# An LSTM bias written into the gate banks by ScalarE instead of added by TensorE products

**Trace summary.** How to read it: one execution, slowest core, us unless ns; L and a number is a source line. 1 busy time by engine, 2 the same in 40 slices (tenths; PEclk the granted TensorE clock), 3 DMA queues, 4 the chain that set the end, 5 groups by cost and what they waited for, 6 DMA issues and landing times. The chain is left out here.

```text
span 2887.1 us, 40550 instructions
## 1 busy us (share of the span) xinstructions
PE 2647.2 (92%) x11024; PEld 1993.2 (69%) x11024; DVE 2414.8 (84%) x3395; ACT 2089.0 (72%) x3107; POOL 534.8 (19%) x634
## 2 busy tenths in 40 slices
PE   4669999999999999999899999999999999987993
PEld 3557777777777777777677777777777777764662
DVE  4589999999999999998899999999999999962444
ACT  2488888888888888888688777778777778742331
POOL 3400000000000000000222222222122222223552
PEclk9889999999999999999999999999999999998996
DMA  9135555555556555555465555555655555612334
GB/s 246 42 83 139 138 138 138 138 138 138 138 138 137 136 137 136 134 136 135 99 142 133 140 125 122 123 137 134 140 127 122 122 133 134 140 59 69 120 119 135
DMA packets 107491, 371.10 MB, mean 129 GB/s; under 512 B 24512, under 2 KB 58304, under 8 KB 74560
## 3 DMA queue, kind: packets, MB, share of 16 engines
q1 hardware_dynamic: 91392, 320.35, 48.9%
q0 software_dynamic: 13824, 46.15, 4.1%
q10 hardware_dynamic: 2240, 4.20, 0.5%
HBM read 315.76 MB, written 54.85 MB: 128 GB/s over the span
## 5 line engine op out<-in xcount | busy, mean ns | idle before, releaser
L909 PE MATMUL ps_o<-wh,turnd 128*128 128x257 f32 x8192 | 1857.7, 381 | 37.2 <-DVE turnd L756 26.9
L909 PEld LDWEIGHTS ps_o<-wh,turnd 128*128 128x128 f32 x8192 | 1535.6, 190 | 320.0 <-issue 60.3
L617 ACT ACTIVATE ex<-raw,small 128x512 f32<-128x512 f32 x1024 | 678.1, 710 | 327.0 <-DVE small L742 327.0
L749 DVE TENSOR_TENSOR raw<-ex,raw 128x1024 f32<-128x1024 f32 x512 | 645.7, 1281 | 123.9 <-ACT raw L621 118.2
L621 ACT ACTIVATE raw<-raw,small 128x512 f32<-128x512 f32 x1024 | 676.2, 708 | 0.0
L719 DVE CUSTOM_DVE_ANT_0 raw<-t_sb,raw 128x2048 f32<-128x2048 f32 x256 | 604.1, 2361 | 44.4 <-ACT raw L607 37.7
L756 DVE STREAM_TRANSPOSE turnd<-raw 128x2048 f32<-128x2048 f32 x256 | 589.8, 2304 | 2.5 <-PE ps_o L909 2.5
L607 ACT ACTIVATE raw<-raw,small 128x2048 f32<-128x2048 f32 x256 | 503.7, 1992 | 112.4 <-DMA raw<-adj 96.4
L538 POOL TENSOR_TENSOR small<-small 128x1 f32<-128x1 f32 x64 | 44.2, 691 | 1098.3 <-DVE small L798 1098.3
L931 PE MATMUL ps_g<-wih,xnT 128*128 128x512 f32 x512 | 242.1, 595 | 0.0
L940 PE MATMUL ps_g<-whh,hT 128*128 128x512 f32 x512 | 230.2, 592 | 1.2 <-ACT xp L638 1.2
(11 more groups left out here) (174 smaller groups left out, 1960.8 us busy)
## 6 DMA issues: line engine op xcount, KB each, us to landing
raw<-adj SPq DMA_DIRECT2D x1024, 256.0 KB, 9.5
xp_dram<-xp POOLq DMA_DIRECT2D x64, 512.0 KB, 2.9
raw<-xp_dram SPq DMA_DIRECT2D x32, 512.0 KB, 3.5
wh<-x SPq DMA_DIRECT2D x32, 256.0 KB, 11.2
x_in<-x SPq DMA_DIRECT2D x64, 128.0 KB, 6.8
x_dram<-x POOLq DMA_DIRECT2D x64, 128.0 KB, 2.3
out<-wh SPq DMA_DIRECT2D x8, 1024.0 KB, 7.8
base_dram<-base POOLq DMA_DIRECT2D x32, 128.0 KB, 2.0
```

The costliest lines, as they stand in the source:

```text
L617: nc.scalar.activation(ex[:, h, g % 2, :], raw[:, u, g, c * W:(c + 1) * W], ACT.Exp, bias=BOUND1[u][:, g:g + 1], scale=1.0)
L749: v.tensor_tensor(both, ex[:, h, :, :], both, ALU.max).then_inc(merged, 1)
L909: last = nc.tensor.matmul(ps_o[u][:, 0:D + 1], turnd[:, c % 2, b * P:(b + 1) * P], wh[:, c * BQ + b, 0:D + 1], start=c == 0 and b == 0, st ...
```

**Old kernel.**

| | before |
|---|---|
| median of 3 runs | 2886.6 us |
| profiled execution, its own time | 2888.69 us |
| span of the profiled execution | 2887.1 us |
| TensorE matmuls (PE), busy | 2647.2 us, 92% |
| VectorE (DVE), busy | 2414.8 us, 84% |
| ScalarE (ACT), busy | 2089.0 us, 72% |
| GpSimd (POOL), busy | 534.8 us, 19% |
| granted TensorE clock, mean | 0.976 of full speed |

**Reference program.**

```python
# x [8192, 256], adj [8192, 8192] of zeros and ones
h = layernorm(x)
Wh = h @ W                                        # graph attention
e = leaky_relu(Wh @ a[:256] + (Wh @ a[256:]).T, 0.2)
e = where(adj > 0, e, -9e15)
x = x + elu(softmax(e, axis=1) @ Wh)

xp = layernorm(x) @ W_ih.T + b_ih + b_hh          # LSTM over the 8192 rows
# per step t:
gates = xp[t] + h @ W_hh.T
i, f, g, o = split(gates, 4)
c = sigmoid(f) * c + sigmoid(i) * tanh(g)
h = sigmoid(o) * tanh(c)
# then logits of h pick which h enter a prefix and a suffix sum:
out = x + 2 * h + prefix(picked h) * fw + suffix(picked h) * bw
```

**Patch.** ScalarE copies the bias, now kept in fp32 in all partitions, into both gate banks, once ahead of the first round and then in every round behind the gates' tanh (`seed_gates`). The input product then adds onto it, without a product that opens the banks. VectorE no longer splits the bias into bf16 pieces. Two small matmuls touch the banks once at the start. The gates' tanh is written into `xp`, the buffer of the stored projection, so it waits for that store, and the next projection's copy waits for the state made from the gates.

```diff
-        bias = sb("bias", [P, G4], BF16)
+        bias = sb("bias", [P, G4])
         xp = sb("xp", [P, G4])
-        gates = sb("gates", [P, G4])
+        gates = xp
...
# setup, VectorE
-                follow(v.tensor_tensor(gates[:, :], gates[:, :], xp[:, :], ALU.add), 1)
-                v.tensor_scalar(gates[:, 0:2 * D], gates[:, 0:2 * D], 0.5, None, ALU.mult)
-                follow(v.tensor_scalar(gates[:, 3 * D:G4], gates[:, 3 * D:G4], 0.5, None, ALU.mult), 2)
-
-                follow(v.tensor_copy(pieces, gates[:, :]), 3)
-                v.tensor_scalar(xp[:, :], pieces, ident[:, 0:1], None, ALU.mult)
-                follow(v.tensor_tensor(gates[:, :], gates[:, :], pieces, ALU.subtract), 4)
-                follow(v.tensor_copy(pieces, gates[:, :]), 5)
-                v.scalar_tensor_tensor(out=xp[:, :], in0=pieces, scalar=ident[:, 1:2], in1=xp[:, :], op0=ALU.mult, op1=ALU.add)
-                follow(v.tensor_tensor(gates[:, :], gates[:, :], pieces, ALU.subtract), 6)
-                follow(v.tensor_copy(pieces, gates[:, :]), 7)
-                v.scalar_tensor_tensor(out=bias[:, :], in0=pieces, scalar=ident[:, 2:3], in1=xp[:, :], op0=ALU.mult, op1=ALU.add)
+                follow(v.tensor_tensor(bias[:, :], bias[:, :], xp[:, :], ALU.add), 1)
+                v.tensor_scalar(bias[:, 0:2 * D], bias[:, 0:2 * D], 0.5, None, ALU.mult)
+                v.tensor_scalar(bias[:, 3 * D:G4], bias[:, 3 * D:G4], 0.5, None, ALU.mult)
...
# rounds, ScalarE
                 def inputs(m):
                     act.wait_ge(in_stored, at(m, 16, 0))
+                    act.wait_ge(h_ready, at(m, 1, 0))
                     act.wait_ge(in_mm, at(m, 1, 1))
                     nc.scalar.copy(xp[:, :], ps_gg[:, :]).then_inc(in_ready, 1)
 
                 def gate_values(m):
+                    act.wait_ge(in_stored, at(m, 16, 16))
                     act.wait_ge(rec_mm, at(m, 1, 1))
                     nc.scalar.activation(gates[:, :], ps_gg[:, :], ACT.Tanh).then_inc(gate_act, 1)
+
+                def seed_gates(m):
+                    if m is not None:
+                        act.wait_ge(gate_act, at(m, 1, 2))
+                    nc.scalar.copy(ps_gg[:, :], bias[:, :]).then_inc(seeded, 1)
...
                     if more >= 1:
                         exponentials(n + 1, 1 - u, 1, 0)
                     if prev:
+                        seed_gates(m)
                         cell_out(m)
                     if more >= 1:
                         exponentials(n + 1, 1 - u, 1, 1)
...
                 mask(1, 1, 0)
+                act.wait_ge(touched, 1)
+                seed_gates(None)
...
# rounds, TensorE
                     if h == 0:
                         pe.wait_ge(xnT_ready, at(m, 1, 1))
-                        pe.wait_ge(gate_act, at(m, 1, 1))
-                    nc.tensor.matmul(ps_g[h], ones_b[:, :], bias[:, h * HALF:(h + 1) * HALF], start=True, stop=False)
+                        pe.wait_ge(seeded, at(m, 1, 1))
                     for k in range(KD):
-                        last = nc.tensor.matmul(ps_g[h], xnT[:, k, :], wih[:, k, h * HALF:(h + 1) * HALF], start=False, stop=k == KD - 1)
+                        last = nc.tensor.matmul(ps_g[h], xnT[:, k, :], wih[:, k, h * HALF:(h + 1) * HALF], start=False, stop=k == KD - 1,
+                                                skip_group_check=True)
...
+                for h in range(2):
+                    last = nc.tensor.matmul(ps_g[h], ident[:, :], wih[:, h, 0:HALF], start=True, stop=True)
+                last.then_inc(touched, 1)
                 top_across(0)
```

More of the change, by code:

```diff
@@ L118, in adj_ffn_kernel @@
         spread = sb("spread", [P, SETS, SETS])
-        ones_b = sb("ones_b", [P, P], BF16)
         flag = sb("flag", [P, 2], I32)
@@ L162, in adj_ffn_kernel @@
         st_out = w1[:, :].rearrange("p (a b) -> p a b", a=2)
-        pieces = other[:, 3072:3072 + G4 // 2].bitcast(BF16)
         BACK = 4
@@ L223, in _ @@
                 act.dma_start(whh[:, :, :], w_hh_t.rearrange("(k p) g -> p k g", p=P)).then_inc(row_loaded, 16)
-                act.dma_start(gates[:, :], b_ih.rearrange("(o g) -> o g", o=1).to_broadcast([P, G4])).then_inc(row_loaded, 16)
+                act.dma_start(bias[:, :], b_ih.rearrange("(o g) -> o g", o=1).to_broadcast([P, G4])).then_inc(row_loaded, 16)
                 act.dma_start(xp[:, :], b_hh.rearrange("(o g) -> o g", o=1).to_broadcast([P, G4])).then_inc(row_loaded, 16)
@@ L229, in _ @@
                 act.dma_start(wl[:, :, :], w_lin_t.rearrange("(k p) g -> p k g", p=P)).then_inc(row_loaded, 16)
-                act.wait_ge(consts, 8)
+                act.wait_ge(consts, 7)
                 nc.scalar.activation(BOUND1[0][:, 0:1], MHALF, ACT.Tanh)
@@ L261, in _ @@
                 nc.gpsimd.memset(BIG, 1e30).then_inc(consts, 1)
-                nc.gpsimd.memset(ones_b[:, :], 1.0).then_inc(consts, 1)
                 nc.gpsimd.memset(wh[:, :, D:D + 1], 1.0).then_inc(consts, 1)
-                pool.wait_ge(consts, 7)
+                pool.wait_ge(consts, 6)
                 nc.gpsimd.affine_select(out=ident[:, :], in_=ident[:, :], compare_op=ALU.is_equal, fill=0.0,
@@ L384, in _ @@
             def _(pe):
-                pe.wait_ge(consts, 8)
+                pe.wait_ge(consts, 7)
                 pe.wait_ge(w_loaded, 32)
@@ L438, in adj_ffn_kernel @@
         rec_mm, gate_act = sem("rec_mm"), sem("gate_act")
+        seeded, touched = sem("seeded"), sem("touched")
         cell, cell_act, h_ready = sem("cell"), sem("cell_act"), sem("h_ready")
```

**Outcome.** The edit cost 1.7% of the run time.

| | before | after |
|---|---|---|
| median | 2885.93 us (4 runs) | 2934.07 us (4 runs, 2932.63 to 2935.38) |
| ratio after / before, 95% interval | | 1.0167 (1.0149 to 1.0184) |
| span of the profiled execution | 2887.1 us | 2933.8 us |
| PE busy | 2647.2 us | 2639.3 us |
| DVE busy | 2414.8 us | 2384.8 us |

The kernel became 48.1 us slower. The page after has these groups of ScalarE and VectorE (count | busy, mean ns of one | idle before, releaser); the third answers the copy in the earlier trace rows, and the product with `ones_b` of the earlier trace rows is gone.

What follows compares the result with a forecast made beforehand. The prediction took a loop of VectorE and ScalarE, not TensorE, to bound the adjacency rounds. From 2886.6 us it added 59 (rounds) and 3 (last round), took off 6 (setup), giving 2942.6; it predicted 2942 us, range 2915 to 2956.

Steps and rivals of the forecast that it cites:

- the direction: Whole kernel: slower by over 0.2%, chance 0.89; within 0.2%, 0.04; faster by over 0.2%, 0.07.
- the mechanism: Adjacency rounds: the copy ahead of the cell's tanh delays last exponentials, mask and VectorE's guard by nearly the whole pass.
- the setup: Before the first guard: VectorE loses 7.9 us of bias splitting; 6 us counted off, as a load may end last.
- the last round: Last round, without exponentials between: the shared buffer's wait for the store may cost 3 us.
- What bounds the rounds: Adjacency stage: VectorE and ScalarE pace the rounds, not TensorE; freed TensorE time, some 0.4 us per round, turns idle.
- The size of the pass: ScalarE's added 128x1024 copy in each round: 0.95 us when queued behind other work, an estimate.
- 62 rounds of the same price: Adjacency rounds: the guard comes later by nearly the whole pass, 62 rounds times 0.95 us, +59 us.

**Why the time rose, and where the prediction was off.**

The prediction forecast 2942 us (2915 to 2956) and the kernel took 2934.07 us. It had the direction and, for the warm-up rounds, the mechanism. In the main rounds another engine had a part in the round's length that it left out, and the terms for the setup and the last round were mis-sized.

**What bounds the rounds.** The prediction said that VectorE and ScalarE pace the adjacency rounds, and that TensorE doesn't in spite of its 92% busy time. This held. With the two bias products taken out of the old kernel and nothing else changed, it took 2885.25 us against 2886.03 us. The Trainium skill, "Trainium Kernel Development and Optimization", Performance Expectations, calls matmul busy time a bad metric of how close a kernel is to its roofline, as matmuls are pipelined; here two products per round could be taken from an engine with 92% of busy time, and nothing was gained. What told it apart was the list of waits: in 2150 us VectorE waited for TensorE twice, 2.3 us in all, and for ScalarE's mask in 57 rounds. (The prediction counted one of the two, the 0.5 us; the other, 1.8 us, came in the first main round and changes nothing in the argument.)

**The main cause.** ScalarE works in one unbroken stretch from the score bounds to the mask that VectorE's next guard waits for. The copy of the bias stands in this stretch, ahead of the cell's tanh, and holds ScalarE for 0.94 us; everything behind it, the last exponentials, the third merge, the mask and the guard, comes later by that, and the kernel took 48.1 us more. Moved behind the copy of the turned state, where ScalarE waited for `adj` anyway, the same copy cost nothing: the kernel took 2880.34 us, 5.7 us under the old one and 53.7 us under the changed one. Made twice in its old place, it cost another 65.3 us. The shared buffer alone changed nothing (2885.27 us against 2886.03 us).

**The size of the pass.** 0.95 us was forecast and 0.94 us measured in the warm-up rounds (36.52 to 37.46 us). The Trainium skill, "ScalarE: Activation LUTs", What ACT_TABLE_LOAD costs, gives an ACTIVATE with immediate scale and bias 186 ns + 0.833 ns for each element, and an overlap of 93 ns back to back; an estimate by it is 0.946 us from start to start for 1024 elements, and 1.039 us for the length. The trace agrees for this copy in the first, 0.94 us until the next instruction; its length was 1.005 us.

**The step that failed: 62 rounds of the same price.** The prediction let the guard come later by nearly the whole pass in each of 62 rounds, +59 us. In the main rounds the price was 0.80 us and not 0.95 us; 61 rounds, warm-up and main, gave +52.8 us together, and the 62nd, the last but one of all, +0.42 us (37.54 against 37.12 us). The kernel before, in a main round:

```profile
1529.98 0.73 POOL L555 TENSOR_TENSOR base<-x,h 128x256 f32<-128x256 f32 x1 [14.46 <-DVE h L821]
1530.00 1.80 DVE L749 TENSOR_TENSOR raw<-ex,raw 128x1024 f32<-128x1024 f32 x1
1530.96 1.42 POOL L559 TENSOR_TENSOR base<-base,w 128x256 f32<-128x256 f32 x1 [0.24 <-POOL base L555]
...
1532.05 2.48 DVE L719 CUSTOM_DVE_ANT_0 raw<-t_sb,raw 128x2048 f32<-128x2048 f32 x1 [0.26 <-ACT raw L607]
```

and the changed one:

```profile
1556.63 0.73 POOL L543 TENSOR_TENSOR base<-x,h 128x256 f32<-128x256 f32 x1 [14.45 <-DVE h L820]
...
1557.60 1.23 DVE L748 TENSOR_TENSOR raw<-ex,raw 128x1024 f32<-128x1024 f32 x1 [1.05 <-ACT raw L609]
1557.61 1.79 POOL L547 TENSOR_TENSOR base<-base,w 128x256 f32<-128x256 f32 x1 [0.24 <-POOL base L543]
...
1559.65 2.29 DVE L718 CUSTOM_DVE_ANT_0 raw<-t_sb,raw 128x2048 f32<-128x2048 f32 x1 [0.83 <-ACT raw L595]
```

In the main rounds alone, GpSimd makes two adds as soon as the new state is there. In the old kernel the second of them ran until 1532.38 us, 0.33 us into the guard, and the guard took 2.48 us instead of 2.29 us. From 1450 us on the guard ended between 2.148 and 2.154 us behind the end of that add in each of the 28 main rounds of the trace: there the add, and not the mask alone, set when the guard was done. In the round of the changed kernel the add is over 0.25 us before the guard starts. So the guard starts 0.95 us later, counted from the gates' tanh (1559.65 - 1550.41 against 1532.05 - 1523.76), and ends 0.76 us later. In every other main round it starts 0.11 or 0.12 us later still, which no wait in the trace explains; the two kinds of round took 0.75 and 0.87 us more than before.

The merge also changed, from 1.80 us beside the first add to 1.23 us, but that alone shortens no round: in the old kernel it was over at 1531.80 us, and the guard then waited for the mask until 1532.05 us. Its length counts only through the second add, which started while the merge ran and ended 0.58 us behind it. VectorE's total busy time fell by 30.0 us, 14.9 us of it in the merges, 5.4 us in the guards and about 8 us in the setup.

The two runs that moved or doubled the copy agree. With the copy moved away the merge started with the first add again and the guard ran into the second one:

```profile
1642.46 0.73 POOL L543 TENSOR_TENSOR base<-x,h 128x256 f32<-128x256 f32 x1 [14.45 <-DVE h L820]
1642.48 1.79 DVE L748 TENSOR_TENSOR raw<-ex,raw 128x1024 f32<-128x1024 f32 x1
1643.44 1.42 POOL L547 TENSOR_TENSOR base<-base,w 128x256 f32<-128x256 f32 x1 [0.24 <-POOL base L543]
...
1644.65 2.35 DVE L718 CUSTOM_DVE_ANT_0 raw<-t_sb,raw 128x2048 f32<-128x2048 f32 x1 [0.38 <-ACT raw L595]
```

This is one of the rounds with the later start: the guard starts 0.12 us later and is 0.12 us shorter than in the old kernel, ends 2.15 us behind the add as before, and the round kept its 39.20 us. With the copy made twice the guard was clear of the adds already, nothing was left to give back, and the second pass cost 1.05 us in a main round and 1.04 us in a warm-up round. The Trainium skill, "SBUF — State Buffer", SBUF: two separate sides, says that a VectorE instruction with two SBUF inputs and a GpSimd instruction that reads SBUF exclude each other for a whole instruction, whichever starts first. The traces agree in who is held up; the merge lost 0.57 us of the 0.71 us that the add still had to run at its start, and the guard 0.19 of 0.33 us. No run took GpSimd's adds away, so their part in the price is read from the traces.

**The setup.** The prediction took 6 us off for the pieces of the bias that VectorE no longer makes. The first guard came 4.62 us earlier and the first round's division 5.20 us. The work removed was 7.9 us, but the loads of `s_perm` (the scores of the rows), issued until 131.3 us and waited for 2.7 us more, then end the stage. These differences hold some luck: in the two other runs that kept the old setup work (the shared buffer alone, and the bias products left out) the first division came at 197.04 and 197.58 us, against 199.77 us in the profile of before, so about 3.5 us is the gain between the means of such traces (198.1 us in three with the old setup, 194.6 us in three with the new).

**The last round.** The prediction put 3 us on the wait of the gates' tanh for the store of the projection. It cost 0.05 us: from the start of the state's product to the tanh it took 3.79 us (2652.14 to 2655.93) against 3.74 us before (2604.28 to 2608.02), since the store, which lands 2.9 us after its issue in the median, has as long as that product to do so. In its place the last round, where TensorE is waited for, became 0.86 us shorter (36.45 against 37.31 us), 0.44 us of it by the bias products that are gone; the other 0.42 us are what the round before it took more.

By measured terms the sum is -5.2 for the setup, +52.8 for the rounds and -0.9 for the end, +46.7 us of span; the medians differ by 48.1 us.

**What to carry to other kernels.**

When work is handed from the engine with the most busy time to one with less, ask first which engine the others wait for, by the list of waits and not by the busy shares; here ScalarE was idle for 28% of the span, but not in the stretch where the copy was put. Inside an engine's fixed order, look for its idle time and put the new work there: the same 1 us copy cost 53.7 us at one place and nothing seven instructions of ScalarE later. A term that is multiplied by the number of rounds should be sized in each kind of round, since a shift also changes what runs beside what: here, by the traces, an engine with 19% of busy time (GpSimd) set the end of a VectorE instruction on the path.

**What the runs showed of the hardware.**

- A VectorE merge of two 128x1024 fp32 operands in SBUF took 1.23 us alone and 1.80 us when it started 0.02 us behind a 128x256 add of GpSimd, which kept its 0.73 us. When it started 0.01 us ahead of such an add, the merge kept its 1.23 us and the add took 1.79 us: the one that started first was not slowed.
- A VectorE guard (two SBUF operands, 128x2048 fp32) that started while such an add was under way ended 2.15 us behind the add's end, within 0.003 us over rounds in which it started 0.33 us ahead of that end, and likewise where it started 0.2 us ahead; alone it took 2.29 us.
- ScalarE wrote 128x1024 fp32 into two PSUM banks in 1005 ns, about as long as it took to read as much from there (994 ns); back to back it cost 0.94 us, and with a semaphore of its own between two such passes 1.04 us.
